# An addition of 128 columns on GpSimd ahead of each indirect transfer of the first retention phase

### What is the reference?

```python
h = _L0_tok_ref(x, conv_w)                  # per token three rows of the table (taps -1, 0, +1), summed
h = h + _L0_attn_ref(_layernorm(h), ...)    # retention, 8 heads
#   q, k = xpos(X @ Wq), xpos(X @ Wk); k = group_norm(k); v = X @ Wv; q = q * sigmoid(q)
#   out = (q @ k^T * decay) @ v;  relu(out + X)
h = h + _L0_ffn_ref(_layernorm(h), ...)     # top 2 of 8 experts for each token
h = h + _L1_attn_ref(_layernorm(h), ...)    # complex retention
h = h + _L1_ffn_ref(_layernorm(h), ...)     # feed-forward, weights merged for each sequence
```

### What does the change do?

Ahead of each gather and each scatter, GpSimd waits for its own previous addition and adds 128 columns of float32 to themselves in a spare piece of SBUF (`tv`, a tile that is loaded only later). The scatters' additions use one part of it and count on `pool_step`, the gathers' use the other and count on `ids_step`, which the copy of the indices counts on too. 384 additions are made in all. `q_sum`, `k_sum` and their place in the step are not touched.

```diff
             def gather(g):
 
                 p = g.par
-                pool.wait_ge(ids_ready, g.n + 1)
+                pool.wait_ge(ids_step, g.n * (GB + 1) + 1)
                 if g.is_past(2):
                     pool.wait_ge(h_ready, g.n - 1)
                 take_ids(g.after())
                 for b in range(GB):
+                    space_out(spare[:, 1, :], ids_step, g.n * (GB + 1) + (b + 2))
                     pool.indirect_dma_start(
...
             def scatter(g, parts):
 
-                if 0 in parts:
-                    pool.wait_ge(placed, g.n + 1)
-                    pool.sem_inc(pool_step)
                 for i in parts:
                     b, k = divmod(i, 2)
+                    if i == 0:
+                        pool.wait_ge(placed, g.n + 1)
+                    space_out(spare[:, 0, :], pool_step, g.n * (2 * GB) + (i + 2))
                     pool.indirect_dma_start(
...
+            def space_out(x, step, n):
+
+                pool.wait_ge(step, n)
+                pool.tensor_tensor(x, x, x, ALU.add).then_inc(step, 1)
...
             pool.memset(ids[:, NB:], 0).then_inc(pool_step, 1)
+            pool.memset(spare, 0.0).then_inc(pool_step, 1)
             pool.wait_ge(ids_loaded, 16)
-            pool.wait_ge(pool_step, 1)
+            pool.wait_ge(pool_step, 2)
...
+            pool.wait_ge(pool_step, NG * (2 * GB) + 2)
+            pool.wait_ge(ids_step, NG * (GB + 1) + 1)
...
+            spare = tv[:, 0:2, :]
```

More of the change, by code:

```diff
@@ L122, in retention_phase @@
 def retention_phase(nc, h_all, w_all, routing, sent_d, ids_d, table_d, wq_d, wqs_d, wkkv_d,
-                    gn_w_d, gn_b_d, tabs_d, tabs_c_d, gate_w_d, gate_c_d, slot_c_d, tags_d):
+                    gn_w_d, gn_b_d, tabs_d, tabs_c_d, gate_w_d, gate_c_d, slot_c_d, tags_d, spare):
     with ExitStack() as ctx:
@@ L235, in retention_phase @@
         consts = sem("consts")
-        ids_ready = sem("ids_ready")
+        ids_step = sem("ids_step")
         tok_made = sem("tok_made")
@@ L321, in take_ids @@
                 pool.tensor_copy(cur_ids[:, g.par * GB:(g.par + 1) * GB],
-                                 ids[:, bass.ds(g.n * GB, GB)]).then_inc(ids_ready, 1)
+                                 ids[:, bass.ds(g.n * GB, GB)]).then_inc(ids_step, 1)
             def gather(g):
                 p = g.par
-                pool.wait_ge(ids_ready, g.n + 1)
+                pool.wait_ge(ids_step, g.n * (GB + 1) + 1)
                 if g.is_past(2):
@@ L370, in step @@
                 if g := s.at(-2):
-                    scatter(g, range(0, GB))
+                    scatter(g, range(GB))
             pool.memset(ids[:, NB:], 0).then_inc(pool_step, 1)
+            pool.memset(spare, 0.0).then_inc(pool_step, 1)
             pool.wait_ge(ids_loaded, 16)
-            pool.wait_ge(pool_step, 1)
+            pool.wait_ge(pool_step, 2)
             take_ids(Group(0, 0, 0))
@@ L2954, in build @@
                        routed.enter_context(nc.sbuf_tensor("ident_b", [P, P], F32)))
+            spare = tv[:, 0:2, :]
             retention_phase(nc, h_all, w_all, routing, sent, a["ids"].bitcast(U32), a["table"], a["wq"],
                             a["wqs"], a["wkkv"], a["gn_w"], a["gn_b"], a["tabs"], a["tabs_c"], a["gate_w"],
-                            a["gate_c"], a["slot_c"], a["tags"])
+                            a["gate_c"], a["slot_c"], a["tags"], spare)
             experts_phase(nc, routing, sent, done, a["pack"], a["fill_tags"])
```

### Where does the old version spend its time?

One profiled execution on the slowest core, in us unless ns is written; L12 is line 12 of the kernel. 1 busy time (PEld: TensorE's weight loads), 2 busy tenths in 40 slices (PEclk: granted clock), 3 DMA queues, 4 the chain that ended last, 5 costly groups with the idle time before them and its releaser, 6 DMA issues. The chain is left out here.

```text
span 2258.1 us, 57460 instructions
## 1 busy us (share of the span) xinstructions
PE 2006.5 (89%) x19420; PEld 1513.2 (67%) x19420; DVE 1469.5 (65%) x4372; ACT 1340.2 (59%) x2844; POOL 1123.3 (50%) x1242
## 2 busy tenths in 40 slices
PE   4888878878878759999999968999999799999997
PEld 2555545555555547777777755777777589999997
DVE  3766666766767533333333337999999668888877
ACT  3655655555556322222222217999999589988985
POOL 4466566566555458887787862112112014333434
PEclk9998998989889769999999988999999899999999
DMA  2111111112111035555555641311110001111111
GB/s 80 55 54 54 58 55 55 55 54 60 51 53 47 29 105 167 166 163 163 161 160 158 164 136 49 132 41 37 46 37 28 6 25 39 44 39 39 39 48 39
DMA packets 113820, 168.88 MB, mean 75 GB/s; under 512 B 19235, under 2 KB 66748, under 8 KB 113573
## 3 DMA queue, kind: packets, MB, share of 16 engines
q1 hardware_dynamic: 87940, 105.22, 16.6%
q0 software_dynamic: 25760, 62.09, 8.6%
HBM read 121.92 MB, written 45.32 MB: 74 GB/s over the span
## 5 line engine op out<-in xcount | busy, mean ns | idle before, releaser
L344 POOL DMA_INDIRECT sent<-a_xn_mid,a_pos_cur x256 | 250.8, 980 | 94.1 <-issue 72.5
L1252 ACT ACTIVATE b_hT<-b_hbank,b_w 128x512 f32<-128x512 f32 (+1 forms) x156 | 98.3, 630 | 320.1 <-PE b_hbank L1222 267.3
L1196 POOL DMA_INDIRECT done<-b_y,b_row x270 | 264.2, 979 | 48.1 <-issue 43.7
L1232 PE MATMUL b_bank<-b_w,b_hT 128*128 128x128 f32 x2160 | 254.2, 275 | 0.9 <-DVE b_hT L1278 0.9
L1278 DVE TENSOR_SCALAR b_hT<-b_hbank,b_w 128x512 f32<-128x512 f32 (+1 forms) x156 | 105.7, 677 | 226.6 <-PE b_hbank L1222 206.4
L1232 PEld LDWEIGHTS b_bank<-b_w,b_hT 128*128 128x128 f32 x2160 | 247.5, 192 | 1.1 <-DVE b_hT L1278 1.1
L1222 PE MATMUL b_hbank<-b_xT,b_w 128*128 128x512 f32 (+1 forms) x624 | 247.2, 539 | 0.8 <-ACT b_xT L1259 0.8
L1485 POOL TENSOR_TENSOR c_k_early<-c_xn,c_k_decay 64x512 f32<-64x512 f32 x32 | 40.8, 1276 | 340.2 <-ACT c_xn L1692 340.2
L450 PE MATMUL a_bank<-a_wkkv,a_xT 128*128 128x384 f32 x256 | 122.4, 563 | 98.0 <-issue 86.3
L744 DVE TENSOR_TENSOR a_masked<-a_scores,a_tabs 128x1024 f32<-128x1024 f32 x128 | 154.7, 1220 | 45.9 <-remote 26.8
L1222 PEld LDWEIGHTS b_hbank<-b_xT,b_w 128*128 128x128 f32 x624 | 113.4, 192 | 87.5 <-issue 83.1
(11 more groups left out here) (245 smaller groups left out, 4728.9 us busy)
## 6 DMA issues: line engine op xcount, KB each, us to landing
b_w<-pack_dram SPq DMA_DIRECT2D x78, 258.0 KB
b_w<-pack_dram SPq DMA_DIRECT2D x78, 256.0 KB
c_rows<-done SPq DMA_DIRECT2D x32, 512.0 KB, 3.9
b_x<-sent SPq DMA_DIRECT2D x57, 260.0 KB
d_b_all<-b_rows SPq DMA_DIRECT2D x32, 256.0 KB, 3.4
out_dram<-h_all SPq DMA_DIRECT2D x32, 256.0 KB, 2.3
b_b<-pack_dram SPq DMA_DIRECT2D x78, 64.5 KB
tv<-tv_dram SPq DMA_DIRECT2D x1, 4736.0 KB, 16.0
```

Of the source, the lines that this page charges most:

```text
L344: pool.indirect_dma_start(out=sent_d, out_offset=bass.IndirectOffsetOnAxis(ap=pos_cur[:, g.par, b, k:k + 1], axis=0), in_=xn_mid[:, g.par, ...
L1196: pool.indirect_dma_start(out=done_d, out_offset=bass.IndirectOffsetOnAxis(ap=row[:, s.k, j:j + 1], axis=0), in_=y[:, s.par, j, :], in_off ...
L1232: m = nc.tensor.matmul(y_bank[s.par][:, j * D:(j + 1) * D], hT[:, c, j * P:(j + 1) * P], w[:, s.par, W2 + c * D:W2 + (c + 1) * D], start=( ...
```

### What were the times without the change?

| what | value |
|---|---|
| median of 3 runs | 2257.84 us (2256.82 to 2259.97) |
| the profiled execution | 2260.11 us, span 2258.1 us |
| busy over the span | PE 89%, DVE 65%, ACT 59%, POOL 50% |
| granted TensorE clock, mean | 0.937 |
| scatters L344 | 256, 980 ns each |
| gathers L332 | 128, 981 ns each |

### Did it help?

Change in run time: -1.6%.

The kernel after the change took 2221.56 us (median of 4 runs, 2218.67 to 2227.4) against 2257.33 us before (4 runs, 2256.67 to 2259.97): a ratio of 0.9843, 95% interval 0.9818 to 0.9867. It is faster by 1.6%, about 36 us, inside the forecast range and 10 us short of the forecast middle.

The account below looks back on a forecast made before the run. The first retention was taken to be bound by a stall ahead of VectorE's gate addition, not a full engine. Saving 1.2 to 1.8 us over about 31 steps, 46 us in the middle, gave 2212 us, range 2180 to 2262.

Parts of the forecast that it names:

- the stall belongs to closely packed transfers: First retention: back-to-back indirect transfers hold up hand-overs between other engines; VectorE's gate addition waits 4.3 us, against 0.78 before any scatter.
- the stall ends when the transfers are spaced by 128 columns: First retention: with additions between transfers, one every 1.52 us instead of 1.28, most of the 3.5 us of stall go.
- GpSimd's list becomes the floor: First retention: once most of the stall goes, GpSimd's own instructions, 21.5 us a step, bound the step.
- The size of that floor: GpSimd's list per step: 12 x 1.52 + 1.28 + 1.26 + 0.7 us, 21.5 us; step expected at 22 to 22.6 us.
- the added work would cost nearly nothing on the path: GpSimd's scatters grow by 1.9 us against 2.22 us idle, its gathers by 1.0 us against 4.66 us idle.
- The strongest way to a slower kernel: First retention: stall lasts as long as the run however spaced, 1.9 us more in 31 steps, 2317 us; slower overall 0.16.

### Why was the prediction right, and where its terms were off?

**The main cause.** In the first retention 8 indirect scatters followed each other on GpSimd, 1.28 us from start to start, and during such a run the results of TensorE reached VectorE and ScalarE late: the small addition on VectorE behind the gate's matmuls began 3.7 us after they had ended by the profile, and VectorE stood idle for 4.2 us ahead of it in a mean step. With an addition ahead of each transfer they start 1.59 us apart, the small addition begins 0.1 us after its matmuls, and the idle time is 1.1 us. Two measurements hold it to the spacing. With the same 384 additions put ahead of the runs instead of between the transfers, the kernel took 1.028 times the time before, and a copy on ScalarE waited 6.7 us in the mean of 22 steps. With additions ahead of the scatters alone it took 0.963, ahead of the gathers alone 0.998.

**That the stall belongs to closely packed transfers** was read from one step without scatters (0.78 us) against those with them (4.3 us), and from the experts' phase, where stores with additions between them leave TensorE almost without waits. For the first retention it held, by the runs just named; the experts' phase was only read, and no run took its additions away. The forecast spoke of the handing over between the other engines in general. It is narrower: all the waits that the profile calls "remote" in the kernel before are ahead of instructions that take something from TensorE. Hand-overs from VectorE came on time within the same run of scatters: in the step whose gate's addition started at 123.56 us, ScalarE took VectorE's centred `k`, done at 117.37 us, at 117.40 us, and TensorE went on with L450 at 123.95 us, 0.2 us after the late addition had ended.

**That the stall ends when the transfers are spaced by 128 columns** held as well, and more fully than the 1.1 us say. TensorE is named as releaser, the addition starts 0.1 us after the matmuls, and in the 22 middle steps the wait is 0.8 us, the same as in the first step, ahead of any scatter.

**That GpSimd's list becomes the floor** held, and is why 99 us less idle time ahead of the gate's addition gave 36 us. Over 22 steps (500.6 us) GpSimd was busy for 448.8 us; with the 0.17 us ahead of each of 264 transfers, 44.9 us, that is 493.7 us, nearly all. Leaving out the gathers' additions shortens the list by about 1.2 us a step; with additions ahead of the scatters alone the step was 21.8 us and not 22.8, and the kernel took 0.963 and not 0.984 of the time before.

**The size of that floor was too low.** The forecast had 0.37 us for an addition of 128 columns, from a line through those of 192 and 512 columns, 1.52 us for addition and transfer, and 21.5 us for the list. The trace has 0.41 us, 1.59 us and 22.8 us. The run of 8 scatters with its additions grew by 2.9 us and not 1.9. Of the 1.3 us that are missing, 0.8 us are twelve times 0.07 us. Another 1.1 us in the step from 390.05 us are two transfers that took longer than the rest, 1.27 us instead of 0.99 and 1.77 instead of 0.96; the forecast's allowance of 0.7 us for the rest of the list was more than enough and takes part of it back. Hence 22.8 us a step and not 22 to 22.6, and 2221.56 us and not 2212.

**That the added work would cost nearly nothing on the path** was a wrong sentence of the forecast, though its sum did not rest on it. It compared the additions with GpSimd's idle time of before (2.22 and 4.66 us), and that idle time went with the stall. Once it had gone, the gathers' 4 additions stood on the path: without them the step was 0.9 us shorter, some 29 us in 31 steps or 1.3% of the time (2.2% by the ratios taken on two chips).

**The strongest way to a slower kernel**, a stall that lasts as long as the run however it is spaced, is refuted for the spacing that was made: from the end of `k_sum` to the start of `q_sum` the run of 8 scatters grew from 10.1 to 13.0 us, and the wait fell.

**What stays open.** The trace doesn't tell what in the hardware is late. The Trainium skill ("Perfetto Trace Analysis", section "Tensor Engine Instruction (MATMUL, LD_WEIGHTS)") says that the end of a matmul in the profile is computed from its size, and that the semaphore goes out only once PSUM has acknowledged the writes. By that, either could be late, the matmul's own end or its semaphore; where ScalarE waited 7.2 us, TensorE had started its next matmul 6.5 us before ScalarE took the result, which no more than leans towards the semaphore. No run here shows which. Nor was it tried whether an instruction between the transfers does something that time alone would not, or whether a shorter run, unspaced, would do as well. The rise of TensorE's granted clock in the first retention, 0.89 to 0.94, came with the shorter waits and was not separated from them.

### What carries over to other kernels?

Where an engine waits some microseconds for a result of TensorE that the trace shows finished long before, and the releaser is "remote" or none, look at what GpSimd does then: a run of indirect transfers 1.3 us apart is a suspect, and in this kernel 0.3 us more between them took the delay away. Space only the run into which hand-overs of TensorE fall, and judge the cost by GpSimd's whole list against the step that is left without the stall, not by its idle time of before. Moving a run without spacing it moves the stall to whatever falls into it then.

### What did the runs show of the hardware that was not expected?

The delay is steep in the distance: 1.28 us from transfer to transfer gave a mean wait of 4.2 us, 1.40 us gave 2.5 us, 1.59 us gave 1.1 us. Measured from the end of the gate's matmuls to the start of the addition, over 22 middle steps, the delay is 3.7, 1.8 and 0.1 us.

In two steps that were looked at, it also went with how far the run had come. In the kernel before, a run of scatters began at 114.98 us. A result that TensorE finished 2.0 us into it was taken by VectorE 0.3 us later, one finished 3.9 us into it by ScalarE 1.8 us later, and the gate's, 4.9 us into it, 3.7 us later. With all additions ahead of the run, which then began at 417.84 us, a result finished 2.2 us into it was taken 0.4 us later, and the transposes of `k`, finished 5.2 us into it, 6.4 us later. No run varied the length of a run.

A second effect came with the change. GpSimd's sum `q_sum` (512 columns) now often falls on a small comparison of VectorE whose two inputs both lie in SBUF. The timeline of VectorE after the change, in two successive steps:

```profile
403.62 2.14 DVE L869 TENSOR_TENSOR a_one_hot<-a_gate_c,a_index 128x32 f32<-128x32 f32 x2
...
424.64 0.29 DVE L869 TENSOR_TENSOR a_one_hot<-a_gate_c,a_index 128x32 f32<-128x32 f32 x2
```

In the first, `q_sum` ran from 404.30 to 405.57 us and the pair of comparisons ended at 405.76 us, having taken 2.14 us; in the second it ran later, from 427.08 us, and they took 0.29 us. The mask, one input of which is in PSUM, keeps its 1.22 us in both kernels. The Trainium skill ("GPSIMD Engine Reference", section "Specifications") says that GpSimd shares its SBUF interfaces with VectorE and contends with instructions that have two inputs in SBUF; these rows agree. Twelve of the 64 comparisons after the change take over 1 us, and each of the twelve ends 0.06 us after the end of `q_sum`; before the change none of them takes over 0.27 us. Four of them begin just inside `q_sum`. The other eight, the one shown among them, begin 0.6 to 0.7 us ahead of it, while the last scatter still runs, and the rows don't show what kept these waiting until `q_sum` began. The other way round, a transfer of GpSimd that begins inside such an instruction of VectorE takes longer; this is the one of 1.77 us:

```profile
410.62 1.33 DVE L784 TENSOR_TENSOR a_kv<-a_kv,a_tabs 128x1024 f32<-128x1024 f32 x1
...
411.02 1.77 POOL L333 DMA_INDIRECT a_rows<-table_dram,a_cur_ids  x1 [0.16 <-issue]
```

It ends 0.84 us after VectorE's product, where a gather otherwise takes 0.96 us. The Trainium skill ("SBUF — State Buffer", section "SBUF: two separate sides") describes the shared pair of ports as a lock that the first comer keeps for its whole instruction; the two rows fit that, and so do the four comparisons that begin inside `q_sum`; the eight that begin ahead of it and end behind it do not fit it plainly. In the kernel before, GpSimd mostly stood idle while VectorE made this product, since `k_sum` waits for it. VectorE's busy time rose from 1469.5 to 1524.8 us in all. No run separates what this cost on the path; GpSimd had no idle time to give in the steps that were looked at.
